# Laying the second chunk's token chain into the first chunk's expert loop

## The edit

The second chunk's chain is laid out anew on all engines: centered rows, maxima and factors beside the first chunk's masks; rounding after the first gate; hidden products, gelu, squares and norms one loop step or more earlier; the layer norm with the summary in steps 5 and 6; transposing, routing and the a-products between `back` and `down`. The second chunk gets a mask buffer of its own, the a-products other banks, `m_hi` and `m_lo` their own homes. High halves of W2, A2 and B2 move from ScalarE to GpSimd; the low halves of W2 and B2 leave the loop. `LEAD` goes from 12 to 14, `MAXIMA_LEAD` from 4 to 6. In the first chunk the second products are reordered and six `busy` matmuls come in.

```diff
-LEAD = 12
-MAXIMA_LEAD = 4
+LEAD = 14
+MAXIMA_LEAD = 6
...
             copy_maxima(0)
+            absolute_sum(0)
...
-                    if i in (5, 17):
-                        absolute_sum((i - 5) // 12)
+                    if i == 17:
+                        absolute_sum(1)
...
-                    if at == PER_TILE - 6 and m + 1 < TILES:
+                    if at == PER_TILE - 10 and m + 1 < TILES:
                         copy_maxima(m + 1)
...
-        m_hi, m_lo = a_hi, a_lo
+        m_hi, m_lo = t["m_hi"], t["m_lo"]
+        masks = [mask, t["mask_1"]]
...
+        def a_bank(c, q):
+            return X[:, q, :] if c == 0 else (Y[:, 1, 0:N], Y[:, 2, 0:N], X[:, 0, :], X[:, 1, :])[q]
...
+                low_half("W2")
+                low_half("B2")
                 x_turned(0)
...
-                add_block(0)
+                block_scaled(0)
+                nums_read(1)
+                block_added(0)
...
@@ VectorE
+            def second_chunk_between(s, at):
+                if at == 0:
+                    if s in (2, 3):
+                        hidden_scaled(1, s - 2)
+                elif at == 1:
+                    if s == 4:
+                        first_factors(1)
+                    if s == 5:
+                        for j in range(CT):
+                            add_first(1, j)
+                        stats(lambda j: xrow(1, j), 1, 2)
+                    if s == 6:
+                        plus_summary(1)
+                        stats(lambda j: d4s[1][:, j, :], 1, 3)
+                elif s == 6:
+                    block_scaled(1)
...
             def experts_chunk(c, e):
-                masked(c, 2 if c == 0 else 0)
+                if c == 0:
+                    masked(c, range(4), 0)
+                    begin_max(e)
+                    begin_factors(e)
+                    masked(c, range(4), 1)
+                else:
+                    masked(c, range(4), 1)
+                gate(c, 0)
                 if e is not None:
-                    begin_max(e)
-                gate(c, 0)
+                    rounded(e)
                 for s in range(1, FT):
...
-                    if c == 0 and s in (4, 5, 6):
-                        low_half(("W2", "A2", "B2")[s - 4])
...
+                    if c == 0 and s == 4:
+                        low_half("A2")
                     gate(c, 2 * s)
-                    if e is not None and s == 1:
-                        begin_factors(e)
-                        rounded(e)
...
                 if e is not None:
-                    plus_summary(e)
-                    stats(lambda j: d4s[e][:, j, :], e, 3)
-                    add_block(e)
+                    for k in range(2):
+                        x_low(e, k)
                 back_masked(c, 0)
+                if e is not None:
+                    top_two(e)
                 back_parts(c, 0)
+                if e is not None:
+                    a_low(e, 0)
+                    a_low(e, 1)
                 back_masked(c, 1)
+                if e is not None:
+                    routing_turned(e)
                 back_parts(c, 1)
                 if e is not None:
-                    for k in range(2):
-                        x_low(e, k)
-                    top_two(e)
-                    routing_turned(e)
+                    masked(e, range(2), 0)
+                    a_low(e, 2)
+                    a_low(e, 3)
+                    masked(e, range(2, 4), 0)
...
@@ TensorE
             def experts_chunk(c, e):
-                if c > 0:
-                    a_products(c)
                 first(c, 0)
+                if c == 0:
+                    spread(c, range(4, 6))
                 for s in range(1, FT):
                     first(c, s)
...
+                        if s == 3:
+                            turn_hidden(e, 0)
+                        if s in (4, 5):
+                            second_product(e, s - 4)
+                        if s == 4:
+                            turn_hidden(e, 1)
+                    second(c, s - 1)
+                    if e is not None and s == 1:
                         turn_xq(e)
...
-                for fs in (range(FT - 2), (FT - 2,), (FT - 1,)):
-                    for q in range(3):
-                        back(c, q, fs)
+                for q in range(3):
+                    back(c, q, range(FT - 2))
+                if e is not None:
+                    turn_z(e)
+                for f in (FT - 2, FT - 1):
+                    for q in range(3):
+                        back(c, q, (f,))
+                if e is not None:
+                    route(e)
                 back(c, 3, range(FT))
+                if e is not None:
+                    a_products(e, range(2))
                 down(c, 0)
                 if e is not None:
-                    turn_z(e)
-                    down(c, 1)
-                    route(e)
-                    down_lora(c, 0)
                     turn_routing(e)
-                    down_lora(c, 1)
-                    spread(e, range(6))
                 else:
                     down_lora(c, 0)
-                    down(c, 1)
-                    down_lora(c, 1)
+                down(c, 1)
+                if e is not None:
+                    spread(e, range(2))
+                    a_products(e, range(2, 4))
+                    spread(e, range(2, 4))
+                    down_lora(c, 0)
+                    spread(e, range(4, 6))
+                down_lora(c, 1)
...
+            busy(6)
             turn_hidden(0, 0)
             turn_nums(1, 0)
+            turn_hidden(0, 1)
             pe.wait_ge(prep("ternary"), 2)
             second_product(0, 0)
-            turn_hidden(0, 1)
+            second_product(0, 1)
             turn_nums(1, 1)
-            second_product(0, 1)
```

More of the change, by code:

```diff
@@ L14 @@
 from contextlib import ExitStack
+import itertools
 import struct
@@ L362, in gpsimd @@
             t["high_half"](pool, "B3")
+            for n in HIGH_POOL[6:]:
+                t["high_half"](pool, n)
         def scalar(act):
@@ L704, in tokens @@
         h, hr = sb("h", [P, 2, F1]), t["hr"]
-        loaded = sb("loaded", [P, 1])
+        loaded = sb("loaded", [P, 8])
+        tables = itertools.count()
         junk, hq = t["junk"], t["hq"]
@@ L808, in tokens @@
         t["decayed"] = decayed
[L811 to L816, removed]
         def low_half(eng, ops, n):
[L820 to L823, removed]
+            eng.wait_ge(prep("high_pool"), HIGH_POOL.index(n) + 1)
             ops.tensor_tensor(t[n + "_lo"], nat[n][:, :, :], t[n + "_hi"], ALU.subtract).then_inc(prep("low_dve"), 1)
@@ L828, in high_half @@
             pool.wait_ge(prep("in_" + n), 16 * pieces_of(n))
+            if n in ("W2", "B2", "A2"):
+                pool.wait_ge(prep("rounded"), 4)
             nc.gpsimd.tensor_scalar(t[n + "_hi"], nat[n][:, :, :], 0.0, 1.0, ALU.add, ALU.mult).then_inc(prep("high_pool"), 1)
@@ L950, in experts_chunk @@
                     weigh(c, 2 * s - 1)
-                    if e is not None and s in (3, 4):
-                        hidden_rounded(e, s - 3)
+                    if e is not None and s in (2, 3):
+                        hidden_rounded(e, s - 2)
+                    if e is not None and s == 5:
+                        rate_and_shift(e, 2)
+                    if e is not None and s == 6:
+                        rate(e, 3)
                     weigh(c, 2 * s)
-                    if e is not None and s == 1:
-                        begin_rate(e)
-                        begin_rounded(e)
-                    if e is not None and s == 4:
+                    if e is not None and s == 3:
                         second_norm(e)
+                    if e is not None and s == 5:
+                        plus_beta(e, "mv", 2)
                 weigh(c, 2 * FT - 1)
                 if e is not None:
-                    rate_and_shift(e, 2)
-                    plus_beta(e, "mv", 2)
-                    rate(e, 3)
                     rate_and_shift(e, 4)
@@ L975, in _ @@
             rate(0, 4)
+            begin_rate(1)
             one_hot(0)
@@ L1006, in a_high, with spread @@
                     need(act, "a_masked", c, 0)
[L1007 to L1014, removed]
+                nc.scalar.copy(a_hi[:, q, :], a_bank(c, q)).then_inc(sem("a_hi"), 1)
+            def spread(c, vs):
+                if 4 in vs:
+                    need(act, "mixed", c, 0)
+                for v in vs:
                     need(act, "spread_ps", c, v + 1)
-                    dst = mask[:, v, :] if v < 4 else rw_rows[:, v - 4, :]
+                    dst = masks[c][:, v, :] if v < 4 else rw_rows[:, v - 4, :]
                     nc.scalar.copy(dst, Y[:, 3 * (v % 2), 0:N]).then_inc(sem("spread"), 1)
@@ L1049, in hidden_turned @@
                 need(act, "y", c, j - 1)
-                nc.scalar.copy(flat(hqT[:, j % 2, :, :]), hqT_banks[j]).then_inc(sem("hqT"), 1)
```

(121 more changed lines are left out.)

25 lines of the change are left out of this document (12 added, 13 removed).

## The computation

```python
x = x + tanh(g_xattn[0]) * attention(layernorm(x), ctx)          # 8 "heads" of 8 rows, softmax over 256 columns
x = x + tanh(g_ffn[0])   * bitnet_ffn(layernorm(x), w1, w2)      # rms norm, round to int8, ternary weights, gelu
x = x + tanh(g_xattn[1]) * (layernorm(layernorm(x) + summary) * gamma + beta)
x = x + tanh(g_ffn[1])   * lora_moe(x)

def lora_moe(x):                      # E=8 experts, rank R=32, top 2 of 8
    probs = softmax(x @ Wg.T);  rw, sel = top_k(probs, 2);  rw /= rw.sum()
    a1, a3 = x @ A1.T, x @ A3.T       # for all experts
    for k in range(2):
        e = sel[:, k]; m = one_hot(e)
        x1 = x @ W1.T + (m * a1[e]) @ B1.T
        x3 = x @ W3.T + (m * a3[e]) @ B3.T
        x2 = silu(x1) * x3
        out += rw[:, k] * (x2 @ W2.T + (m * (x2 @ A2[e].T)) @ B2.T)
```

## The kernel as it stood

| | |
|---|---|
| time, median of 3 | 263.65 us (262.83 to 266.04) |
| profiled execution: its time, its span | 263.09 us, 261.3 us |
| TensorE (PE) busy | 191.9 us, 73% |
| VectorE (DVE) busy | 166.0 us, 64% |
| ScalarE (ACT) busy | 108.4 us, 41% |
| GpSimd (POOL) busy | 96.7 us, 37% |
| mean granted TensorE clock of the slowest core | 0.902 |

### One profiled run, no edit

The page is one execution under the profiler, slowest core; times in us unless marked ns, Lnnn a source line. Parts: engine busy times, 40 slices in busy tenths (PEclk is TensorE's granted clock), DMA queues, the critical chain, the costliest instruction groups (busy, mean ns, idle before and its releaser), DMA issues.

```text
span 261.3 us, 4345 instructions; the slowest of 8 cores (253.9 to 261.3 us)
## 1 busy us (share of the span) xinstructions
PE 191.9 (73%) x1582; PEld 128.7 (49%) x1582; DVE 166.0 (64%) x383; ACT 108.4 (41%) x218; POOL 96.7 (37%) x146
## 2 busy tenths in 40 slices
PE   0065318757388998791969949789939699999995
PEld 0050003323125332461646737578827458888884
DVE  5879818758349774767776134998774635354651
ACT  8110019674553479891145129534233044232400
POOL 5568610190553021225110522696631102555500
PEclk9999999999957799868595979999986959999999
DMA  5374999995720001200000000000000010000001
GB/s 151 100 211 129 261 291 233 329 283 172 207 93 0 3 3 26 67 0 0 1 0 3 0 3 1 0 3 1 3 0 0 0 40 3 0 3 1 4 0 40
DMA packets 13091, 17.39 MB, mean 67 GB/s; under 512 B 2109, under 2 KB 8830, under 8 KB 13070
## 3 DMA queue, kind: packets, MB, share of 16 engines
q1 hardware_dynamic: 12654, 16.67, 22.4%
q10 hardware_dynamic: 416, 0.46, 0.7%
HBM read 14.89 MB, written 2.16 MB: 65 GB/s over the span
## 4 chain that ended last, share of the span: by engine, by line
PE 44%; DVE 13%; POOL 13%; issue 12%; DMA 11%; ACT 6%; SPq 1%; POOLq 0%; DVEq 0%; ACTq 0%
PE bank L1586 25%; DMA pack<-neg_rows 8%; PE bank L544 5%; PE bank L606 5%; ACT probs L449 2%; POOL first L895 2%; POOL first L901 2%; PE bank L640 2%; DVE st L1183 1%; DMA pack<-parts_scratch 1%; POOL early L922 1%; DMA rows<-in_rows_dram 1%; PE bank L1751 1%; POOL first L890 1%; PE bank L633 1%
## 5 line engine op out<-in xcount | busy, mean ns | idle before, releaser
L519 DVE TENSOR_REDUCE neg_max<-bank 128x4 f32<-128x1024 f32 x32 | 38.2, 1221 | 21.7 <-PE bank L544 21.4
L449 ACT ACTIVATE probs<-bank 128x512 f32<-128x512 f32 x64 | 35.2, 599 | 31.6 <-PE bank L544 30.3
L544 PE MATMUL bank<-pack 64*128 64x256 bf16 x256 | 27.5, 331 | 26.4 <-DMA pack<-neg_rows 11.9
L1586 PE MATMUL bank<-first,halves 128*128 128x256 bf16 x336 | 41.7, 282 | 0.0
L1586 PEld LDWEIGHTS bank<-first,halves 128*128 128x128 bf16 x336 | 34.1, 102 | 4.9
L544 PEld LDWEIGHTS bank<-pack 64*128 64x128 bf16 x256 | 10.7, 104 | 48.1 <-DMA pack<-neg_rows 13.4
L1586 PE MATMUL bank<-early,halves 128*128 128x256 bf16 x216 | 30.5, 295 | 3.3 <-DVE first L1205 2.9
L1205 DVE TENSOR_TENSOR first<-first,bank 128x256 f32<-128x256 f32 x28 | 11.6, 418 | 24.1 <-ACT first L991 10.3
L1586 PEld LDWEIGHTS bank<-early,halves 128*128 128x128 bf16 x216 | 21.2, 105 | 10.6 <-DVE first L1205 4.8
L890 POOL TENSOR_TENSOR first<-first,early 128x256 f32<-128x256 f32 x14 | 12.3, 876 | 36.7 <-DVE first L1205 24.4
L991 ACT ACTIVATE first<-bank 128x256 f32<-128x256 f32 x28 | 10.6, 383 | 35.9 <-PE bank L1586 35.7
(11 more groups left out here) (219 smaller groups left out, 313.1 us busy)
## 6 DMA issues: line engine op xcount, KB each, us to landing
pack<-parts_scratch SPq DMA_DIRECT2D x21, 128.0 KB, 3.8
first<-in_L_ffn_w_dram SPq DMA_DIRECT2D x8, 256.0 KB, 5.4
first<-in_L_ffn_W_dram SPq DMA_DIRECT2D x8, 224.0 KB, 5.0
spare<-in_L_ffn_B_dram SPq DMA_DIRECT2D x8, 224.0 KB, 6.4
parts_scratch<-early SPq DMA_DIRECT2D x8, 192.0 KB, 3.9
rows<-in_rows_dram SPq DMA_DIRECT2D x4, 256.0 KB, 4.3
pack<-in_L_ffn_W_dram SPq DMA_DIRECT2D x3, 256.0 KB, 10.8
pack<-in_L_ffn_A_dram SPq DMA_DIRECT2D x3, 256.0 KB, 4.8
```

The source lines that it names most:

```text
L449: nc.scalar.activation(probs[:, i % PROBS, :, :].rearrange("p a q -> p (a q)"), s2[:, place_of_head[i] % 3, :], ACT.Exp, scale=SCALE).then ...
L519: nc.vector.tensor_reduce(neg_max[:, T % 2, :, h, :, 0], s1[:, 2 * (n % 2):2 * (n % 2) + 2, :].rearrange("p b (m l) -> p b m l", m=2), AX. ...
L544: return nc.tensor.matmul(out, pack[rows, T, side, h, k * P:(k + 1) * P], pack[rows, T, 1 - side, h, :], start=True, stop=True)
L1586: last = mm(out, lhs[a], rhs[b], start=start and i == k == 0, stop=stop and 3 * i + k == n - 1, skip_group_check=True)
```

## On the chip

The edit saved 5.0% of the run time.

The changed kernel takes 250.51 us (median of 4, 249.43 to 251.73) against 263.24 us before (262.12 to 266.04): ratio 0.950, 95% interval 0.941 to 0.959. The stage times come from one profile each.

A forecast was written before the change was run, and what follows sets the result against it. From the first chunk's experts on, TensorE sets the end: mostly its products, the rest waits for the second chunk's chain or lower-clock products. Terms summed to 17.0 us, 14 kept: 249.5 us, range 243 to 258.

The forecast's parts named there:

- the 3 us held back: Of the 17.0 us summed only 14 were kept, since in-order streams are packed more tightly and some waits come back elsewhere.
- The start: TensorE's 4.43 us wait for the second chunk's rounded rows: starting its chain beside the first chunk's masks gains 4.0.
- The end: TensorE's waits for back masks (4.20 us) and the second chunk's routing (2.13 us): 5.0 of 6.33 us gained.
- The clock: Products at the lower clock behind the back-mask and routing waits lose 2.2 and 1.9 us: 3.0 of 4.1 us gained.
- The middle of the loop: TensorE's 2.28 us gate wait: W2's low half (2.02 us) leaves VectorE, layer norm work comes in; 1.0 us gained.
- The attention: TensorE's 4.25 us wait for the last tile's maxima: longer leads and an earlier copy hide 3 us, including what follows.
- The reordered second products: Second products between attention and experts, put in another order: 1 us gained.
- The way to the slower side: Late in the loop, norms before VectorE's gates stall TensorE each step; six stalls cost 20 us, 270 us; slower 0.04.

## Review

### Why the prediction was right, and which steps of it were not

The forecast was 249.5 us in a range of 243 to 258, faster by 14 us; the change brought 12.7 us (263.24 to 250.51). The main cause is the one it named first: the second chunk's serial chain now starts beside the first chunk's masks and ends its norms inside the first chunk's expert loop, so that TensorE no longer stands for it. From the first chunk's first expert product to the second chunk's experts, the stage below, TensorE took 78.5 us before and 66.5 us after. With the loop alone put back, the end kept, the kernel took 260.4 us and the stage 76.0 us, and all of that is waiting (17.8 us of waits against 8.1). With the end alone put back it took 252.1 us and 68.0 us. Each with the other in place, the loop is thus worth 9.5 us of the stage and the refilled end 1.5.

That 14 lies near 12.7 is in part luck. Of the waits in the stage 10.0 us were booked and 6.3 came; of the clock 3.0 were booked and 5.7 came; of the stretch ahead of the stage 4 were booked and 0.7 are left for it. Of the 17 booked that makes 12.7, and the 3 us held back for waits that come back elsewhere happen to cover the difference. Step by step:

- **The start, 4.0 of a 4.43 us wait: right.** The wait for the second chunk's rounded rows went, 0.68 us came in behind it, 3.75 us net; with the old loop put back it was 4.43 us again.
- **The end, 5.0 of 6.33 us (4.20 for back masks, 2.13 for routing): mis-sized, and its cause misplaced.** Both waits went, but 1.27 us and 2.71 us came in: by the kernel's text the back products wait for a gate standing behind the second chunk's summary and statistics on VectorE (1.50, 0.75 and 0.25 us), and the normed rows arrive late. 2.35 us are left of the 5.0. The 4.20 us went because the norms end early in the loop: with the old end put back it did not return, only the 2.13 us did. With the old loop put back and the new end kept, TensorE stood 10.49 us for the normed rows.
- **The clock, 3.0 of 4.1 us: about right for the end, too small for the stage.** Before, the granted clock was 0.50, the lower of its two levels (1.2 of 2.4 GHz), behind the end's waits, and 21 products took 4.66 us against 2.46; after, the stretch of routing and a-products has 1.00. Of the end's products only 18 are still slow: 3.62 us, where 21 take 2.45 in the same kernel, so 1.5 us lost and about 2.6 regained. The Trainium skill, "TensorE: Matmul & The Clock Gate", Part 1, lists two states of the gate, half and full rate; the trace agrees with these 0.50 and 1.00. What was not in the sum: near the stage's start, 12 expert products took 2.74 us before in the slowest core and take 1.48 now. Two of the eight cores had these at full speed before and more products at the lower clock behind the 4.43 and the 2.28 us wait instead, and their stage was as long (78.2 us). Which part of the change gave the 5.7 us stays open: with the loop alone or the end alone put back TensorE's busy time in the stage stayed at 58 us, against 64 before. No run put back alone what both of these keep: the reordered second products, the six `busy` matmuls, the high halves on GpSimd and the low halves of W2 and B2 out of the loop.
- **The middle of the loop, 1.0 of 2.28 us: wrong.** The prediction counted the low half of W2 leaving the loop. But the low half of A2, as long (2.02 us), moved up into the very place that W2's had left, ahead of the same gate and directly behind the second chunk's factors, and the wait was 2.44 us. Moved alone to a place where VectorE was idle, it cut the wait to 0.51 us, the stage to 62.8 us and the time to 245.5 us: a 2.02 us operation in the wrong place cost 3.7 us of the stage, 1.9 by the wait and most of the rest by slow products behind it (12 in 2.76 us instead of 1.47). The other 1.3 us of the time are not in the stage, and this move does not explain them. The Trainium skill, "PSUM — Partial Sum Buffer", Engine vs sequencer instructions, calls the queues of ScalarE, VectorE and GpSimd strict FIFO; the trace agrees: the gate, whose inputs were there by 163.2 us, ran at 165.17, as that operation ended.
- **The attention, 3 us: about right for the median core, and read from the wrong tile.** The 4.25 us wait for maxima was the third tile's, not the last tile's; it occurs in four of eight cores before and in six after, and the slowest core still waits 4.83 us. The gain came from the first two tiles, whose waits had not been counted: the three together went from 8.9 to 5.4 us in the median core and from 11.9 to 9.0 in the slowest. With the old leads put back the first expert product comes 3.7 us later in the median core and 2.3 in the slowest. Of this the time shows 1.4 us (251.9 against 250.5), which is not clear of the spread. The longer leads alone in the old kernel left the stage at 78.2 us; what they bring to its time stays open, as one execution of 258.8 us is all there is.
- **The reordered second products, 1 us: wrong.** From the first chunk's rounded rows to its first expert product the median core took 34.9 us before and 36.4 after. The 24 a-products in that stretch are 1.7 us slower (4.45 against 2.78 us in the slowest cores); no run shows which of the changes there made them so. With this and other slow products, the slowest core has its first expert product at 137.7 us, against 137.5 before, in spite of the shorter waits.
- **The way to the slower side**, norms ahead of gates holding TensorE at every step, happened once, at 1.27 us, and the 45 products behind that wait ran at full speed (5.07 us). The example given for it, the 2.28 us wait, has full-speed products behind it in the slowest core (6 in 0.83 us); in another core 24 take 4.45 instead of 2.78 us.

### What to carry to other kernels

Where a serial chain of the next block and a dense loop of this one share in-order engines, start the chain at the first idle place, and for each long operation ask which gate stands directly behind it: place it where its engine waits anyway. A wait of TensorE can have a second price in the products behind it (1.3 us behind the 2.44 us wait, none behind the 1.27 us one), so count both from the rows. A wait seen in the slowest core's trace is to be looked up in the other cores before a gain is booked on it.

### What had not been expected

The maxima of a tile are a small DMA whose landing did not follow its issue. These are the lines of the third tile's issue on ScalarE's queue, of the kernel before (core 1) and of the changed one (core 3):

```profile
64.57 0.55 ACTq L378 DMA_DIRECT2D pack<-neg_rows  x1
```

```profile
60.81 0.55 ACTq L381 DMA_DIRECT2D pack<-neg_rows  x1
```

It was issued 3.8 us earlier and used 0.9 us later (73.80 against 72.87 us): 13.0 us from issue to use against 8.3. In core 1 of the changed kernel it was 8.3 us (59.00 to 67.32). The fourth tile's copy, of the same 16 KB, was issued at 80.90 us, when the DMA engines were 0.01 busy (78 to 84 us), and its packets were through 1.5 us later, as in every core of both kernels. The third tile's packets moved between 8.2 and 12.4 us after the issue in the slowest core, and from 68 to 74 us the DMA engines were 0.93 busy, so the weights that load on the same engines are the likely reason; no run took them away. Why its first packet came only after 8.2 us stays open, as from 62 to 68 us the engines were only 0.43 busy.
